# Layer-norm statistics in five groups, a reordered passage between two stages, and seven identity products at the start of TensorE's program

**Profiler page.** One profiled execution on the slowest core, in us unless ns is written; L12 is line 12 of the kernel. 1 busy time (PEld: TensorE's weight loads), 2 busy tenths in 40 slices (PEclk: granted clock), 3 DMA queues, 4 the chain that ended last, 5 costly groups with the idle time before them and its releaser, 6 DMA issues.

```text
span 379.3 us, 8607 instructions
## 1 busy us (share of the span) xinstructions
PE 356.4 (94%) x2848; PEld 346.2 (91%) x2848; DVE 252.6 (67%) x698; ACT 212.1 (56%) x487; POOL 113.3 (30%) x120
## 2 busy tenths in 40 slices
PE   1899999999999999899999999999999999999990
PEld 0688999999999989899999999999999999999990
DVE  4697787888888887889668566575665755432110
ACT  4467434544454456773587755677556774345530
POOL 4000000535355252531334213332133321334221
PEclk9999999999999999999999999999999999999997
DMA  8950544756565546349468667675796877952220
GB/s 263 403 196 2 185 162 148 276 185 244 193 229 211 186 149 203 112 128 264 67 163 252 191 151 168 139 194 155 190 329 151 330 190 188 315 95 47 49 51 9
DMA packets 34693, 67.95 MB, mean 179 GB/s; under 512 B 5858, under 2 KB 26468, under 8 KB 31588
## 3 DMA queue, kind: packets, MB, share of 16 engines
q1 hardware_dynamic: 27940, 59.09, 47.5%
q0 software_dynamic: 6720, 8.46, 12.6%
HBM read 51.66 MB, written 16.40 MB: 179 GB/s over the span
## 4 chain that ended last, share of the span: by engine, by line
PE 74%; DVE 10%; DMA 8%; issue 3%; ACT 1%; SPq 1%; POOLq 0%; DVEq 0%; ACTq 0%
PE mid L1187 13%; PE far L1187 12%; PE both L1327 7%; PE both L1329 7%; PE both L1328 7%; PE both L1221 6%; PE both L1223 6%; PE both L1222 6%; PE both L1398 3%; DMA zg<-rows 3%; DMA adj_raw<-adj_t 2%; PE bank L1266 2%; PE far L1387 2%; PE mid L1387 2%; DMA rows<-zeros 1%
## 5 line engine op out<-in xcount | busy, mean ns | idle before, releaser
L530 POOL DMA_INDIRECT out<-y_c,kept x36 | 59.2, 1645 | 82.2 <-issue 77.4
L504 POOL DMA_INDIRECT rows<-zr,slot_i x32 | 44.4, 1388 | 112.3 <-DVE slot_i L914 106.4
L1221 PE MATMUL both<-split 128*128 128x258 f32 x256 | 76.1, 297 | 0.0
L1327 PE MATMUL both<-split,h_hi 128*128 128x256 f32 x256 | 73.9, 289 | 0.8 <-DVE h_lo L1073 0.6
L1329 PE MATMUL both<-split,h_lo 128*128 128x256 f32 x256 | 72.2, 282 | 0.0
L1328 PE MATMUL both<-split,h_hi 128*128 128x256 f32 x256 | 72.2, 282 | 0.0
L1223 PE MATMUL both<-split 128*128 128x258 f32 x256 | 72.1, 282 | 0.0
L1222 PE MATMUL both<-split 128*128 128x256 f32 x256 | 72.0, 281 | 0.0
L1073 DVE TENSOR_TENSOR h_lo<-h_raw,h_hi 128x512 fp32r<-128x512 f32 x64 | 44.1, 693 | 16.5 <-ACT h_hi L675 15.2
L577 ACT ACTIVATE split<-adj_raw 128x1024 fp32r<-128x1024 f32 x32 | 33.6, 1056 | 34.5 <-PE both L1223 30.4
L1327 PEld LDWEIGHTS both<-split,h_hi 128*128 128x128 f32 x256 | 48.5, 190 | 1.4 <-issue 0.8
(11 more groups left out here) (196 smaller groups left out, 660.5 us busy)
## 6 DMA issues: line engine op xcount, KB each, us to landing
adj_raw<-adj_t SPq DMA_DIRECT2D x16, 1024.0 KB
w_raw<-w SPq DMA_DIRECT2D x32, 512.0 KB, 5.8
rows<-zeros SPq DMA_DIRECT2D x10, 520.0 KB, 11.2
zg<-rows SPq DMA_DIRECT2D x18, 260.0 KB
x_sb<-x SPq DMA_DIRECT2D x4, 512.0 KB, 5.7
out<-x SPq DMA_DIRECT2D x16, 128.0 KB, 1.7
x_sb<-w SPq DMA_DIRECT2D x2, 1024.0 KB
self_sb<-w SPq DMA_DIRECT2D x2, 1024.0 KB
```

Source lines behind the costliest of these rows:

```text
L504: pool.indirect_dma_start(rows, Rows(slot_i[:, r, c:c + 1], 0), zr[:, r, :], None).then_inc(row_out[r][c], 16)
L530: pool.indirect_dma_start(out, Rows(kept[:, b, j:j + 1], 0), y_c[:, b, j, :], None, bounds_check=N - 1, oob_is_err=False, compute_op=ALU.a ...
L1221: pe.matmul(bank[b][:, 0:G1], hi[:, jj], g_hi[:, j, :], start=(j == 0), stop=False, skip_group_check=True)
L1327: pe.matmul(o, h_hi[:, c, t], w_hi[:, d], start=(c == 0), stop=False, skip_group_check=True)
```

**Old kernel.**

| | us |
|---|---|
| median of 3 runs (lowest, highest) | 380.45 (379.93, 381.51) |
| the profiled execution | 381.12 |
| its span, first to last instruction | 379.3 |
| PE busy | 356.4 (94%) |
| DVE busy | 252.6 (67%) |
| ACT busy | 212.1 (56%) |
| POOL busy | 113.3 (30%) |
| the chain of work that ended last, share on PE, DVE, DMA | 74%, 10%, 8% |

**Reference program.**

```python
def gnn(h, adj, Wn, bn, Ws, bs):
    deg = adj.sum(1, keepdims=True) + 1e-5
    return relu((adj / deg) @ h @ Wn.T + bn + h @ Ws.T + bs)

def ffn(x, Wg, bg, W1, b1, W2, b2):          # 8 experts, 256 -> 1024 -> 256
    top_p, top_i = top_k(softmax(x @ Wg + bg), 2)
    top_p = top_p / top_p.sum(-1, keepdims=True)
    h = relu(einsum('td,edf->etf', x, W1) + b1)
    y = einsum('etf,efd->etd', h, W2) + b2
    return einsum('te,etd->td', combine(top_p, top_i), y)

x = x + gnn(layernorm(x), adj, ...)
x = x + ffn(layernorm(x), ...)
```

**Modification.** Statistics and normalisation go in groups of 2, 2, 4, 4 and 4 tiles, loads of x included. ACT normalises the first two tiles ahead of splitting the weights. PE's program has three products of the identity with itself ahead of the first transposes and four behind them, into a bank that nothing reads then, and does the transposes of pair 2 between the two halves of the features of pair 1.

In the passage SP reads the rows of slots 0 and 1 ahead of storing tile 13 (T - 3) and ahead of loading the first chunk of the next weights. DVE splits the first chunk of expert 1 between `hidden(0, 1)` and `placed(T - 2)`, and makes the counts and the factors of slot 0 among the splits of the third and fourth chunk. `units()` is cut in two: `unit_counts()` (12 operations) stays in slot 1, `unit_table()` (14 operations) moves to slot 2.

```diff
+    GROUPS = [0, 2, 4, 8, 12]
@@ SP
-                for i in (T - 4, T - 3):
-                    store(i, i % 2)
-                load_weights(0, 1, 1)
+                store(T - 4, T % 2)
                 sp.wait_ge(first_fill, 16 * EARLY)
                 for r in range(RING):
                     for c in range(TOPK):
                         sp.wait_ge(row_out[r][c], 16 * ((SEEN - r + RING - 1) // RING))
                 for s in range(EARLY):
                     main_rows(s)
+                store(T - 3, 1 - T % 2)
+                load_weights(0, 1, 1)
                 load_weights(1, 1, 1)
@@ ACT
                 root_of(0)
+                normed(0)
+                normed(1)
                 act.wait_ge(gw_in, 32)
                 act.activation(gw_hi[:], gw_raw[:], ACT.Copy).then_inc(gw_split, 1)
-                normed(0)
-                normed(1)
                 act.wait_ge(bias_ps, 1)
                 act.activation(bias[:], bank[6][:, 0:D], ACT.Copy).then_inc(bias_ready, 1)
                 rows_high(0)
+                root_of(1)
                 normed(2)
                 normed(3)
-                root_of(1)
                 rows_high(1)
+                root_of(2)
                 normed(4)
                 normed(5)
@@ DVE, opening
-                for t in range(4):
+                for t in (0, 1):
                     moments(t)
                 norms(0)
+                for t in (2, 3):
+                    moments(t)
                 dve.wait_ge(gw_split, 1)
                 dve.tensor_tensor(gw_lo[:], gw_raw[:], gw_hi[:], ALU.subtract).then_inc(gw_split, 1)
-                for t in (4, 5):
+                rows_low(0)
+                norms(1)
+                for t in range(4, 8):
                     moments(t)
-                rows_low(0)
-                for t in (6, 7):
-                    moments(t)
-                norms(1)
-                moments(8)
+                norms(2)
                 rows_low(1)
-                for t in (9, 10):
+                for t in (8, 9, 10):
                     moments(t)
@@ DVE, slot
                     if isinstance(s, int) and s == 1:
-                        units()
+                        unit_counts()
+                    if isinstance(s, int) and s == 2:
+                        unit_table()
                     biased(s, v, n)
@@ DVE, passage
                 hidden(0, 1, SLOT)
+                low_w(1, 0, 1)
                 placed(T - 2)
                 hidden(0, 2, SLOT)
                 picked(T - 1)
                 hidden(0, 3, SLOT)
                 placed(T - 1)
-                low_w(1, 0, 1)
                 low_w(1, 1, 1)
                 low_z(1, SLOT)
+                low_w(1, 2, 1)
                 counts()
+                low_w(1, 3, 1)
                 coefs(0, 0, iota_e[:, 0:1], SLOT)
-                low_w(1, 2, 1)
-                low_w(1, 3, 1)
                 biased(0, 0, SLOT)
@@ PE
+                def spin(n):
+                    for _ in range(n):
+                        pe.matmul(bank[7][:, 0:P], ident[:], ident[:], start=True, stop=True)
+                spin(3)
                 rows_t(0)
+                spin(4)
                 pe.wait_ge(gw_split, 2)
                 features(0, 0)
                 rows_t(1)
                 features(0, 1).then_inc(gs_ps, 1)
-                for p in range(T // 2):
-                    if p > 0:
+                features(1, 0)
+                rows_t(2)
+                features(1, 1).then_inc(gs_ps, 1)
+                for p in range(1, T // 2):
+                    if p > 1:
                         features(p, 0)
                         features(p, 1).then_inc(gs_ps, 1)
```

More of the change, by code:

```diff
@@ L61, in sb, with group @@
             return ctx.enter_context(nc.sbuf_tensor(name, shape, dt))
+        def group(j):
+            return slice(GROUPS[j], GROUPS[j + 1] if j + 1 < len(GROUPS) else T)
         def sem(name):
@@ L193, in row_split @@
             return h_lo[:].rearrange("p a t -> p (a t)")[:, (2 * (p % 2) + part) * 2 * D:(2 * (p % 2) + part + 1) * 2 * D]
-        x_in = sems("x_in", 4)
+        x_in = sems("x_in", len(GROUPS))
         gw_in, bias_in, gate_in = sem("gw_in"), sem("bias_in"), sem("gate_in")
@@ L274, in load_x @@
                 def load_x(j):
-                    sp.dma_start(x_sb[:, 4 * j:4 * j + 4, :], x_v[:, 4 * j:4 * j + 4, :]).then_inc(x_in[j], 16)
+                    sp.dma_start(x_sb[:, group(j), :], x_v[:, group(j), :]).then_inc(x_in[j], 16)
                 load_x(0)
@@ L281, in _ @@
                 sp.dma_start(bias_rows[1:2, :], b_self[None, :]).then_inc(bias_in, 16)
-                for j in range(1, 4):
+                for j in range(1, len(GROUPS)):
                     load_x(j)
@@ L554, in root_of @@
                     act.wait_ge(var_all, j + 1)
-                    act.activation(ln[:, 1, 4 * j:4 * j + 4], ln[:, 0, 4 * j:4 * j + 4], ACT.Sqrt).then_inc(std_all, 1)
+                    act.activation(ln[:, 1, group(j)], ln[:, 0, group(j)], ACT.Sqrt).then_inc(std_all, 1)
                 def normed(i):
-                    if i % 4 == 0:
-                        act.wait_ge(ln_ready, i // 4 + 1)
+                    if i in GROUPS:
+                        act.wait_ge(ln_ready, GROUPS.index(i) + 1)
                     act.activation(hn(i // 2)[:, i % 2 * D:i % 2 * D + D][:, None, :], x_sb[:, i:i + 1, :], ACT.Identity, scale=ln[:, 4, i:i + 1],
@@ L594, in _ @@
                     if p in (1, 3):
-                        root_of(2 + p // 2)
+                        root_of(3 + p // 2)
                     features_high(p)
@@ L791, in moments @@
                 def moments(t):
-                    if t % 4 == 0:
-                        dve.wait_ge(x_in[t // 4], 16)
+                    if t in GROUPS:
+                        dve.wait_ge(x_in[GROUPS.index(t)], 16)
                     link(dve.bn_stats(stats[:, t, :], x_sb[:, t, :]))
                     last = dve.bn_aggr(mv[:, t, :], stats[:, t, :])
-                    if t % 4 == 3:
+                    if t + 1 in GROUPS or t + 1 == T:
                         link(last)
-                        q = slice(t - 3, t + 1)
+                        q = group(max(j for j in range(len(GROUPS)) if GROUPS[j] <= t))
                         dve.tensor_scalar(ln[:, 0, q], mv[:, q, 1], EPS, None, ALU.add).then_inc(var_all, 1)
                 def norms(j):
-                    q = slice(4 * j, 4 * j + 4)
+                    q = group(j)
                     dve.wait_ge(std_all, j + 1)
@@ L852, in _ @@
                     if p in (1, 3):
-                        norms(2 + p // 2)
+                        norms(3 + p // 2)
                     features(p)
@@ L1006, in counts, with over, unit_counts @@
                     dve.tensor_scalar(past[:], past_f[:], NOWHERE, None, ALU.mult).then_inc(past_ready, 1)
-                def units():
-                    def over(ap):
-                        return ap[:, None, :].to_broadcast([P, NS, E])
+                def over(ap):
+                    return ap[:, None, :].to_broadcast([P, NS, E])
+                def unit_counts():
                     tlink(dve.tensor_tensor(seg_n[:, 0, :], seg[:, 1, :], seg[:, 0, :], ALU.subtract))
@@ L1026, in units, with unit_table @@
                     tlink(dve.tensor_tensor(sel[:], ge[:, :, 0:E], ge[:, :, 1:E + 1], ALU.subtract))
+                def unit_table():
                     tlink(dve.tensor_tensor(prod[:], sel[:], over(iota_e[:]), ALU.mult))
```

**Estimate beforehand.** PE was taken as the bound (74% of the chain, busy 94% of the span). Gains of 1.2 + 0.35 + 0.6 = 2.15 us put the profiled execution at 379.0, the median at 378.3; forecast 377.7 to 378.9, range 376.7 to 380.2.

**Outcome.** Run time went down by 0.7%.

The changed kernel takes 378.09 us (median of 7 runs, 377.56 to 378.92) against 380.45 us (7 runs, 379.93 to 382.68): a ratio of 0.993, interval 0.9908 to 0.9953. The forecast was 378.3. The profiled execution takes 378.09 us, with a span of 376.3; PE is busy for 357.7 us of it (95%).

A forecast was written before the change was run, and what follows sets the result against it.

The forecast's parts named there:

- Opening: Start of the kernel up to aggregation: halved first load and identities make DVE's `features(0)` and pair 5 earlier, gaining 1.2 us.
- rival (b): Opening: the clock does not rise earlier or first loads land no earlier; gain only 0.5 us, time 379.0; chance 0.2.
- One branch: Opening: if the bias rows land at 6.20 as before, the identities end at 9.2 and the path loses 0.3 us.
- Passage, the two waits: PE's waits at slots 0 and 1 go, but a new 1.25 us wait at slot 2's transposes leaves 0.35 us.
- (a): Passage and opening: slot 2's rows land 1.9 us after issue and the opening gains 1.6 us; 377.2 us; chance 0.2.
- (c): Passage: slot 2's rows land after 4.5 us, the passage loses 1.0 us, nothing is left; 380.2 us; chance 0.1.
- The table: Passage, slot 2: cutting `units()` in two removes PE's wait for a split of slot 2, 0.6 us.
- The sum: Whole kernel: 1.2 + 0.35 + 0.6 = 2.15 us; profiled execution 381.12 to 379.0, as a median 378.3.
- the 1.3 us at slot 0: Passage: PE's wait for the first sorted rows goes by an earlier SP read; `low_z(0)` then limits slot 0's gain to 0.7 us.

The follow-up runs named there:

- e1: The changed kernel without its seven identity products, all else kept: 381.35 us median, 0.9999 of before.
- e10: e1 with ten identity products ahead of slot 2's transposes, where PE waited 2.5 us: 379.98 us, 0.9971 of before.
- e5: The changed kernel itself, run once more beside the experiments of another chip: 378.46 us, 0.9943 of before.
- e4: The changed kernel with the factors of slot 0 moved ahead of the split of chunk 3: 378.17 us, 0.9931 of before.
- e9: The changed kernel with the whole units table, all 26 operations, in slot 1 again: 378.56 us, 0.9947 of before.
- e8: The kernel before with six identity products ahead of slot 0's transposes, filling the wait there: 380.87 us, 1.0004 of before.
- e3: The kernel before with the changed passage alone, its opening as before: 379.99 us, 0.9997 of before.
- e2: The changed kernel with the passage of before, so the changed opening alone: 380.9 us, 0.9987 of before.
- e11: e2 with six identity products ahead of slot 0's transposes, where PE waited 2.0 us: 379.39 us, 0.9969 of before.
- e6: The changed kernel with SP's reads of slots 0 and 1 back behind both stores and the weight load: 379.27 us, 0.9968 of before.
- e7: The changed kernel with fourteen transposes of the identity in place of the seven identity products: 378.04 us, 0.9942 of before.

**Why the prediction was right.**

**Opening: right, 1.2 us forecast and 1.19 seen** (aggregation from 39.67 to 38.48). Statistics were put at 3.74 and came at 3.83, `rows_low(0)` 9.7 and 9.81, `features(0)` 17.2 and 17.06. The clock rose within the first tile, nearly as taken, and e1 and e10 price that at 0.9 and 0.5 us: rival (b), which gave the opening 0.5 us, would have been nearer without the identities (0.3 to 0.7 left). One branch was under-sized: bias rows that land at 6.20 were to cost 0.3 us, and landings at 6.35 (e5) and 6.61 (e4) came with an aggregation at 39.47 and 39.90, 1.0 and 1.4 us later. In the profile that is compared here they landed at 5.53, near the 5.57 of the sum. Two things in the sum were off and cost nothing. The second load landed at 7.13, so that DVE waited 0.68 us for it, and the four identities behind the transposes ended 0.3 us after `rows_low(0)`; PE waited 0.98 us at 15.59 for DVE anyway.

**Passage, the two waits: right in its times, once the clock of the passage is set 1.56 us earlier** instead of the opening's 1.2 (`low_z(0)` from 144.16 to 142.60, which the prediction had taken not to move but for the opening). Less 1.56, the prediction has slot 0 at 143.34 (seen 143.33), slot 1 at 158.49 (158.47), SP's read at 162.94 (162.74), the landing at 165.54 and PE's wait at 1.25 (165.61 and 1.18). What is left of the two waits is 1.85 - 1.56 = 0.3 us, forecast 0.35. The rivals that set the landing of slot 2's rows at 1.9 us or at 4.5 us, (a) and (c), are out: it took 2.9 us in the changed kernel (162.74 to 165.61), 2.6 forecast. What the step had wrong is that the factors alone hold the read. The last scatter lands within 0.1 us of them, and e4 shows that it holds the read as well. In before it had even come last: it started at 161.02 and landed 2.5 us later, at 163.5, while the factors ended at 163.20. The time came out right since both ended together; "the factors come earlier" would have been a wrong remedy.

**The table: under-sized.** 0.6 us was forecast, the wait of PE. From slot 2's transposes to its second layer it was 167.46 to 180.60 before and 165.61 to 177.89 after, 0.86 us less, and e9 puts 0.7 us of this to the cut. The 0.62 us of the wait that the list names are most of it; the rest lies in PE's own rows, and the list of waits doesn't hold it.

**The sum: its two errors nearly cancelled.** The steps gave 2.15 us; the two profiles differ by 381.12 - 378.09 = 3.03. The rest is 0.37 us in the aggregation, 0.2 to 0.3 at the table, and some 0.3 us behind it, where among others a wait of 0.16 us for rows at 334.66 is gone. The 0.37 us go with one load of the adjacency, for which ACT waited 4.1 us before and not after. That is argued, not shown by a run of its own, but three more profiles have this wait, and the longer it is the later PE comes: 2.7 us in e8, 3.8 in e3 and 4.0 in e10, and PE reaches slot 0's transposes 0.0, 0.1 and 0.3 us later than in the profiles without it, counted from the start of the aggregation. On the other side the forecast took it that the profiled execution of after would lie 0.67 us above its median, as that of before did; it lies on it. So 378.3 against 378.09 is a better agreement than the working earned.

**What the prediction did not see at all is how the medians come about.** A third of the executions of before lose 2.3 us to the clock (382.35 against 380.0), which falls in the wait at slot 0, as e8 makes likely. Without these before stands at 380.0, and the change is worth 1.8 us; with them its median is 380.4. The forecast priced the 1.3 us at slot 0 as a wait and found it to be nearly paid back at slot 2. It was also a risk, and the changed kernel, whose waits in the passage are 1.2 us or less, runs without it (0 of 13). That is one reason why the halves do not add up: the opening alone makes the wait at slot 0 longer (2.0 us) and the clock falls in half of the executions (e2). It is not the only one. With that wait filled, 0.4 to 0.6 us of the opening's gain reaches the end (e11 379.4 against 379.8 without falls on that chip, 380.0 over all), and the passage alone gives 0.1 to 0.2 us by the executions without a fall (e3): 0.8 us at most, where both together give 1.8. The rows show where much of the rest goes: with one half alone the last scatter lands 4.1 to 4.3 us after its start and PE waits 0.8 to 1.9 us for the rows of slot 2 (e2, e3, e11); with both it lands after 3.1 to 3.4 us, and before it landed after 2.5, with no wait there.

**Open:** why the last scatter lands 3.0 to 3.4 us after its start in the changed kernel and its near variants and 4.1 to 4.8 us in the others (in e1 the read behind it goes 5.1 us after that start, 159.82 to 164.97); and what decides whether the bias rows land at 5.5 or at 6.3 us. In e3, that its three long executions lost their clock at slot 2 is argued from e10 and not run.

**What to carry to other kernels.**

When TensorE waits ahead of dense work (here for 1.3 to 2.5 us), look at the granted clock just behind the wait and at the clock of every execution, not only at the wait: a median over two kinds of executions hides both a gain and a loss, and filling the wait with products that nobody reads tells whether the clock is the cause, if there are enough executions. Where two engines hold the same transfer, find by the rows which ends last and how close the other one is, before moving either. And price a moved piece against the clock that its stage will have, as an earlier stage shifts everything behind it.

**What the runs showed of the hardware.**

- TensorE's granted clock fell to 0.50 for 3 us behind an idle time of 2.0 us in e2, and stayed at 1.00 in e6 behind 1.9 us. Executions with a low mean clock take 1.5 to 2.3 us longer than the others of their kernel (e3 1.5, e6 1.6, e1 and e2 1.8, before 2.3). More executions had a low mean clock where the profile's wait is longer (3 of 12 at 1.9 us, 6 of 12 at 2.0, 8 of 12 at 2.5, none at 1.2), but its length alone doesn't decide: with 1.6 us at slot 1 all 24 executions of e8 and e11 kept their clock, and before has a low one in 27 of 81 with 1.3 us at slot 0. The waits are those of one profile each, and the executions that fell may have waited longer.
- Transposes of the identity raised the clock like products (in e7 the last eight took 1.34 us and the first six products 1.63; without either, these products took 2.90).
- The last scatter of the passage landed 2.5 to 4.8 us after its start in thirteen profiles; the changed kernel and its near variants (3.0 to 3.4) stand apart from the six other variants (4.1 to 4.8).
- The bias rows landed at 5.53 in one execution of the changed kernel and at 6.35 in another, and the aggregation began 1.0 us later in the second.
- In the opening the granted clock of the windows was 1.00 while products took twice their time: there the length of the rows tells the level, and the column doesn't.
